# Writing the causal mask from ScalarE into one of two score banks, gate columns beside the values' weights, and earlier scatters, in a macaron block

## The chip, the cores and the metric

The kernel runs on one NeuronCore of a Trainium2 chip. The metric is the device time of one launch, in microseconds; the median of three runs of the kernel before is 755.56 us (753.05 to 756.52).

The core's engines run side by side, each in its own program order, and wait for each other by semaphores: TensorE (PE in the profile; its weight loads are PEld), VectorE (DVE), ScalarE (ACT), GpSimd (POOL) and SyncE (SP), which issues most of the DMAs. TensorE writes into eight banks of PSUM; the other engines read them.

## The reference

A block of three residual parts on x of 16 x 256 tokens with 256 features (float32). Cut to what matters:

```python
x = x + 0.5 * ffn(layernorm(x), gate_w, gate_up_proj, down_proj)
x = x + attn(layernorm(x), w_qkv, w_out)
x = x + 0.5 * ffn(layernorm(x), gate_w, gate_up_proj, down_proj)

def attn(x, w_qkv, w_out):          # 16 heads of 16
    q, k, v = (x @ w_qkv).reshape(b, s, 3, 16, 16)[:, :, 0], ...
    scores = einsum("bqhd,bkhd->bhqk", q / 4, k)
    scores = where(row >= column, scores, -1e10)
    return einsum("bhqk,bkhd->bqhd", softmax(scores), v).reshape(b, s, 256) @ w_out

def ffn(x, gate_w, gate_up_proj, down_proj):   # 16 experts, each token goes to 2
    p = sigmoid(x @ gate_w.T); p = p / sum(p)
    w, idx = top_k(p, 2); w = w / sum(w)
    y = for each expert: (silu(gate) * up) @ down
    return sum over the two experts of w * y
```

## The kernel before, in words

**Stages.** The first feed-forward part takes 0 to 200 us of the span: load, layer norm and routing up to 60, then 80 tiles of 128 gathered rows, each an expert's. Attention takes 200 to 590, in 16 batches (below: blocks) of 256 tokens. The second feed-forward part, 80 tiles again, ends at 757. Its routing and the scatter of its rows to the experts run inside attention: the 32 token tiles fall into three classes by `CUT = (0, 16, 28, 32)`, and each class is routed, placed and scattered by itself.

**The order of the attention.** Each engine has a table (`PE_TURN`, `ACT_TURN`, `DVE_TURN`, `POOL_TURN`, `SP_TURN`) of steps (offset, kind, number). `batches` (L400) runs through the table once a turn and calls each step for block turn + offset, so that several blocks overlap: while block b's scores are made, block b-1's exponentials run and block b+1's Q and K are made. The order on an engine is that of its table; semaphores hold a step until its inputs are there. Nothing else schedules.

**One block's attention.**
- NORM (L582) transposes the normalised rows, ScalarE copies them to `anT`. Q and K (L613) and V (L620) are products of `anT` with the weights. GATE (L589) makes the second feed-forward part's gate logits of the same rows, four products with `gwT_centred` into bank 4; two small activations (L747) carry them off.
- Q and K are each split into three bf16 parts (HI L766, MID L770 on ScalarE; LEFT L1014, LOW L1019 on VectorE), which SyncE's DMAs stack along the contraction (L551).
- SCORE (L635) comes in twelve units: units 0 to 3 are four heads by 128 queries and 128 keys, units 4 to 11 two heads by 128 and 256. Even units go to bank 3, odd ones to bank 4. Each ends with a product of `ident_b` and `future` (L638) that adds -1e30 to the keys after the query. VectorE then takes the row maxima (L1024). SCORE n waits until the maximum of unit n-2 is taken, which frees its bank. MAX (L643, L782, L1030) turns the maxima into three more rows of q.
- T (L660) makes the scores of the block before once more, transposed and with the maximum subtracted by those rows, in twelve units over banks 0 to 2. ScalarE takes the exponentials (L790), GpSimd zeroes the masked ones (L525), PV (L674) multiplies with the values, four times a block, into two halves of bank 7; ScalarE copies the result to `oT` (L778). The exponentials' buffers `pr0`, `pr1` are two deep by groups of three units: the first unit of a group waits for the PV two groups back.
- UN (L682), TR (L689) and PR (L694, 272 columns: 256 of the projection and 16 more of the gate's) finish the block; VectorE adds to x (L1047) and to the gate's logits (L1046).

**Routing and rows of the second part.** ODDS (L737) takes the exponential of the gate's logits. Class 0's routing steps (L809 on; the reciprocal is L815) run one or two at a time between maxima from block 8 on. Class 1's steps begin after the last block but one. `ROWS_AT` says after which exponentials ScalarE writes the normalised rows (L721); GpSimd scatters them with indirect DMAs (L468), two a token tile, from turn 13.

**Start.** VectorE fills the ones' rows of the third kT buffer (L1975) ahead of the first layer norm's statistics (L1720).

## Time and profile before

| | |
|---|---|
| median of 3 runs | 755.56 us (753.05 to 756.52) |
| the profiled execution's own time | 758.68 us |
| its span, first to last instruction | 756.9 us |
| TensorE busy, share of the span | 652.4 us, 86% |
| VectorE | 525.9 us, 69% |
| ScalarE | 419.7 us, 55% |
| GpSimd | 415.6 us, 55% |
| chain that ended last, by engine | PE 62%, DVE 18%, POOL 6%, DMA 5%, issue 4%, ACT 2% |

Some 1.8 us of the profiled execution lie outside the span; it is 3.1 us above the median. Busy shares are means over the three stages, and they hide what bounds one of them. The chain is followed back from the last instruction, at each step to what released it. In the chain a piece of TensorE stands where its result is out; in the timelines an instruction's time also holds its way through the engine, so neighbours on one engine overlap there, and the time that one takes of its engine's queue is the distance between two starts. The clock is the share of full speed that was granted to TensorE.

### The profile page before, as it was taken

The page shows a single profiled execution, that of the slowest core. Times are in us where ns is not written, and L with a number is a line of the kernel's source. Part 1 is how long each engine was busy: PE and PEld are TensorE (multiplying, and loading weights), DVE is VectorE, ACT ScalarE, POOL GpSimd, SP SyncE. Part 2 cuts the span into 40 slices and gives each one's busy share as a digit, 9 for nine tenths or more (in the row PEclk, how much of TensorE's full clock was granted, in tenths as well). Part 3 has the DMA queues.
Part 4 walks back from the last instruction along what each step waited for, and adds up shares of the span by engine and source line. Part 5 has one row for each costly group of instructions (what it writes and reads, how often), then busy time and mean ns, then how long its engine had stood idle before and what let it go on. Part 6 is the DMA issues. An engine that isn't in the chain of part 4 may idle for free.

```text
span 756.9 us, 17380 instructions
## 1 busy us (share of the span) xinstructions
PE 652.4 (86%) x5383; PEld 522.3 (69%) x5384; DVE 525.9 (69%) x1644; ACT 419.7 (55%) x1024; POOL 415.6 (55%) x557
## 2 busy tenths in 40 slices
PE   1738999999868999999999989999877697899990
PEld 1527989997746777677777756767553586899980
DVE  7888554443567788988777798886658663244887
ACT  1625567666324555565655536556666585477750
POOL 5214455677352455554444454335877687777661
PEclk9957999999999999999999989999997699899995
DMA  7793355667573444443334433234441534766988
GB/s 248 237 353 110 108 168 174 172 189 167 121 193 107 128 117 118 115 116 103 105 104 124 128 92 97 80 81 136 132 173 67 171 125 164 233 189 192 358 304 297
DMA packets 96920, 121.04 MB, mean 160 GB/s; under 512 B 12352, under 2 KB 83280, under 8 KB 96848
## 3 DMA queue, kind: packets, MB, share of 16 engines
q1 hardware_dynamic: 82992, 81.82, 35.8%
q0 software_dynamic: 13824, 38.29, 17.7%
q8 instruction: 39, 0.64, 0.4%
q14 instruction: 33, 0.27, 0.1%
q10 hardware_dynamic: 32, 0.02, 0.0%
HBM read 51.99 MB, written 38.34 MB: 119 GB/s over the span
## 4 chain that ended last, share of the span: by engine, by line
PE 62%; DVE 18%; POOL 6%; DMA 5%; issue 4%; ACT 2%; SPq 1%; DVEq 0%; POOLq 0%; ACTq 0%
PE bank L1212 8%; PE bank L1522 8%; PE bank L613 7%; PE bank L674 5%; PE bank L694 4%; PE bank L635 4%; DVE mx L1024 4%; PE bank L1529 4%; PE bank L620 4%; PE bank L1224 4%; PE bank L660 3%; PE bank L638 2%; DVE stats L1720 2%; PE bank L1513 2%; PE bank L1202 2%
## 5 line engine op out<-in xcount | busy, mean ns | idle before, releaser
L525 POOL TENSOR_SCALAR_AFFINE_SELECT pr<-pr 128x512 f32<-128x512 f32 x128 | 80.6, 653 | 127.7 <-ACT pr L790 127.2
L1024 DVE TENSOR_REDUCE mx<-bank 128x2 f32<-128x512 f32 (+1 forms) x192 | 127.4, 682 | 18.1 <-PE bank L638 16.8
L790 ACT ACTIVATE pr<-bank 128x512 f32<-128x512 f32 x192 | 105.3, 603 | 30.2 <-PE bank L660 15.7
L1362 POOL DMA_INDIRECT spare<-normed,source x80 | 76.8, 959 | 75.0 <-PE bank L1513 42.6
L1170 POOL DMA_INDIRECT returned<-shared,source x80 | 77.3, 966 | 31.0 <-DVE shared L1300 16.7
L1212 PE MATMUL bank<-xeT,shared 128*128 128x128 f32 x640 | 88.1, 282 | 4.0 <-ACT xeT L1265 4.0
L1522 PE MATMUL bank<-xeT,shared 128*128 128x128 f32 x640 | 87.0, 280 | 0.1
L1212 PEld LDWEIGHTS bank<-xeT,shared 128*128 128x128 f32 x640 | 81.2, 199 | 4.3 <-issue 4.2
L1522 PEld LDWEIGHTS bank<-xeT,shared 128*128 128x128 f32 x640 | 80.3, 197 | 0.6 <-issue 0.5
L432 POOL DMA_INDIRECT gathered_rows<-grouped,slot x64 | 67.1, 1048 | 14.9 <-issue 11.8
L1784 DVE TENSOR_TENSOR act_rows<-bank,act_rows 128x128 f32<-128x128 f32 x80 | 23.3, 292 | 61.7 <-ACT act_rows L1653 61.4
L1293 DVE TENSOR_TENSOR act_rows<-bank,act_rows 128x128 f32<-128x128 f32 x80 | 23.3, 291 | 59.9 <-ACT act_rows L1281 59.9
L613 PE MATMUL bank<-anT,wqk 128*128 128x256 f32 x256 | 62.3, 389 | 1.7 <-ACT anT L761 1.7
L674 PE MATMUL bank<-pr,v_sb 128*32 128x256 f32 (+1 forms) x1024 | 58.1, 347 | 5.6 <-POOL pr L525 5.6
L638 PE MATMUL bank<-future,ident_b 128*128 128x256 bf16 (+1 forms) x192 | 60.1, 313 | 0.0
L635 PE MATMUL bank<-shared 112*128 112x256 bf16 (+1 forms) x352 | 52.0, 251 | 8.5 <-DVE mx L1024 6.4
L613 PEld LDWEIGHTS bank<-anT,wqk 128*128 128x128 f32 x256 | 47.5, 195 | 8.1 <-ACT anT L761 2.5
L778 ACT COPY oT<-bank 128x256 f32<-128x256 f32 x64 | 23.9, 373 | 50.3 <-PE bank L674 50.1
L674 PEld LDWEIGHTS bank<-pr,v_sb 128*32 128x32 f32 x1024 | 27.6, 113 | 34.5 <-issue 15.7
L1224 PE MATMUL bank<-wd_sb,act_rows 128*128 x160 | 49.1, 389 | 1.6 <-DVE act_rows L1293 1.6
L1529 PE MATMUL bank<-wd_sb,act_rows 128*128 x160 | 48.9, 388 | 0.3
L1259 ACT COPY shared<-wgu_sb 128x512 f32 x80 | 48.8, 612 | 0.0
(344 smaller groups left out, 1466.0 us busy)
## 6 DMA issues: line engine op xcount, KB each, us to landing
shared<-parts SPq DMA_DIRECT2D x154, 128.0 KB
grouped<-pr SPq DMA_DIRECT2D x80, 132.0 KB
spare<-grouped SPq DMA_DIRECT2D x80, 132.0 KB, 2.5
spare<-parts SPq DMA_DIRECT2D x70, 128.0 KB
...
```

The lines of the kernel that those rows point to most:

```text
L525: nc.gpsimd.affine_select(out=m, in_=m, compare_op=ALU.is_ge, fill=0.0, base=0, pattern=[[0, 4], [1, P]], channel_multiplier=-1).then_inc( ...
L613: last = nc.tensor.matmul(dst[:, e * S:(e + 1) * S], wqk[:, c, x, e, :], anT[:, c, :], start=(c == 0), stop=(c == HC - 1))
L635: nc.tensor.matmul(dst[:, i * w:(i + 1) * w], q[0:ROWS, h0 + i, u * P:(u + 1) * P], k[0:ROWS, h0 + i, 0:w], start=(i == 0), stop=False, sk ...
L674: last = nc.tensor.matmul(bankC[j * VW:(j + 1) * VW, cols + kt * P:cols + S], v_sb[b % 2][:, kt, 4 * n + j, :], rhs, start=(kt == 0), stop ...
L790: nc.scalar.activation(dst.rearrange("p h n -> p (h n)"), bank[n % 3][:, :], ACT.Exp).then_inc(at["exp_ready"], 1)
L1024: nc.vector.tensor_reduce(mx[:, u, h0:h0 + nh], bank[3 + n % 2][:, :].rearrange("p (h k) -> p h k", h=nh), AX.X, ALU.max).then_inc(at["max ...
L1170: nc.gpsimd.indirect_dma_start(into, bass.IndirectOffsetOnAxis(idx[:, j:j + 1], 0), yl[j % PLACES_Y], None)\
L1212: last = nc.tensor.matmul(bank[2 + u][:, h * P:(h + 1) * P], wgu_l[u][:, c, h * I:(h + 1) * I], xeT[:, u, c, :], start=(c == 0), stop=(c = ...
L1224: nc.tensor.matmul(bank[6 + u][:, 0:H], hid[:, u, :], wd_sb[:, e, :], start=True, stop=True).then_inc(l["down_done"], 1)
L1362: nc.gpsimd.indirect_dma_start(xe[r], None, normed, bass.IndirectOffsetOnAxis(source[:, j:j + 1], 0)).then_inc(xe_loaded[r], 16)
L1522: last = nc.tensor.matmul(bank[2 + u][:, h * P:(h + 1) * P], wgu_tile[u][:, c, h * I:(h + 1) * I], xeT[:, u, c, :], start=(c == 0), stop=( ...
L1529: nc.tensor.matmul(bank[6 + u][:, 0:H], hid[:, u, :], wd_sb[:, e, :], start=True, stop=True).then_inc(s["down_done"], 1)
```

## The change

1. *Mask.* Odd score units (but unit 1 of block 0) get no mask product. ScalarE writes the mask of 512 columns into bank 4 (PRESET, a copy from SBUF), once the maximum of unit n-2 is taken, and the unit's products add onto it; they wait for the preset. `future` shrinks to 256 columns, half of them zero. 95 of 192 mask products go.
2. *Gate.* The 16 gate columns stand beside the 256 of `wv`; GATE is gone. V's halves go to two banks, the later half first, and ScalarE takes each with a copy and a small activation.
3. *Order.* TensorE's and ScalarE's tables are rearranged around it.
4. *Routing and scatters.* Class 0 is routed in fewer turns and its scatters begin at turn 12, step 8, so that all 32 run in the loop, where it was 30. Class 1's first 14 steps are drawn from block 14's ROUTE 4 to 7. Row writes move with them.
5. *Start.* The fill of kT's rows goes from VectorE to GpSimd; two copies on ScalarE go ahead of its wait for Q's and K's weights; block 0's MID Q and VectorE's LOW Q come sooner.

```diff
-        gwT_centred = xn[:, 1, 0:HC * E].rearrange("p (c e) -> p c e", e=E)
...
-        wv = sb("wv", [P, HC, H])
+        wv = sb("wv", [P, HC, H + E])
+        gwT_centred = wv[:, :, H:H + E]
...
-        future = sb("future", [P, 4, P], BF16)
+        future = sb("future", [P, 2 * P], BF16)
...
-        PE_TURN = [(-1, SCORE, 3), (-2, PASSED, 0), (-2, T, 5), (-2, T, 6), (-1, SCORE, 4), (-2, PV, 0), (-1, SCORE, 5),
-                   (-2, T, 7), (-2, T, 8), (-1, SCORE, 6), (-2, T, 9), (0, COUNT, 0), (-2, COUNT, 1), (-1, SCORE, 7), (-2, PV, 1),
-                   (-2, T, 10), (-2, T, 11), (-1, SCORE, 8), (-1, SCORE, 9), (-2, PV, 2), (0, V, 0), (-2, PV, 3),
-                   (-1, SCORE, 10), (1, NORM, 0), (-1, SCORE, 11), (-2, UN, 0), (-2, UN, 1), (1, Q, 0), (-1, MAX, 0), (-2, TR, 0), (1, K, 0),
-                   (1, GATE, 0), (-2, TR, 1), (-2, PR, 0), (-2, PR, 1), (0, SCORE, 0), (-1, T, 0), (0, SCORE, 1), (-1, T, 1),
+        PE_TURN = [(-2, T, 5), (-1, SCORE, 3), (-2, PASSED, 0), (-2, T, 6), (-1, SCORE, 4), (-2, PV, 0),
+                   (-2, T, 7), (-2, T, 8), (-1, SCORE, 5), (-1, SCORE, 6), (-2, T, 9), (0, COUNT, 0), (-2, COUNT, 1), (-2, PV, 1),
+                   (-1, SCORE, 7), (-2, T, 10), (-1, SCORE, 8), (-2, T, 11), (-1, SCORE, 9), (-2, PV, 2), (0, V, 0), (-2, PV, 3),
+                   (-1, SCORE, 10), (-1, SCORE, 11), (1, NORM, 0), (-2, UN, 0), (-2, UN, 1), (1, Q, 0), (-1, MAX, 0), (-2, TR, 0), (1, K, 0),
+                   (-2, TR, 1), (-2, PR, 0), (-2, PR, 1), (0, SCORE, 0), (-1, T, 0), (0, SCORE, 1), (-1, T, 1),
                    (-1, T, 2), (-1, T, 3), (0, SCORE, 2), (-1, T, 4)]
-        ACT_TURN = [(12, MID_Q, 0), (12, HI_K, 0), (10, T, 0), (10, T, 1), (10, T, 2), (10, T, 3), (10, ROW_L, 1), (10, T, 4),
-                    (10, T, 5), (10, T, 6), (10, PV, 0), (10, T, 7), (10, T, 8), (10, ROW_L, 2), (10, PV, 1), (10, T, 9),
-                    (9, ODDS, 0), (10, T, 10), (12, CC, 0), (10, T, 11), (10, PV, 2), (12, MID_K, 0), (10, PV, 3), (12, V, 0), (13, NORM, 0),
-                    (10, ROW_L, 3), (11, MAX, 0), (13, HI_Q, 0), (10, TR, 0), (10, TR, 1), (13, GATE, 0), (10, ROW_L, 4)]
+        ACT_TURN = [(12, MID_Q, 0), (12, HI_K, 0), (10, T, 0), (10, T, 1), (10, T, 2), (10, T, 3), (11, PRESET, 3), (10, ROW_L, 1), (10, T, 4),
+                    (10, T, 5), (10, T, 6), (11, PRESET, 5), (10, PV, 0), (9, ODDS, 0), (10, T, 7), (10, T, 8), (10, ROW_L, 2),
+                    (11, PRESET, 7), (10, PV, 1), (10, T, 9), (10, T, 10), (11, PRESET, 9), (12, CC, 0), (10, T, 11), (10, PV, 2), (12, MID_K, 0),
+                    (12, V, 1), (11, PRESET, 11), (10, PV, 3), (12, V, 0), (13, NORM, 0), (10, ROW_L, 3), (11, MAX, 0), (13, HI_Q, 0), (10, TR, 0), (10, TR, 1),
+                    (13, FIRST, 0), (10, ROW_L, 4), (12, PRESET, 1)]
...
+        def is_preset(b, n):
+
+            return n % 2 == 1 and (b > 0 or n > 1)
+
+        def presets_to(b, n):
+
+            return 6 * b + n // 2
...
-        SCATTER_FROM = 13
-        scattered_first = [0]
+        SCATTER_FROM, PLACED_AT = 12, 8
...
-                elif kind == GATE:
-                    pe.wait_ge(at["anT_ready"], b + 1)
-                    for u in range(2):
-                        for c in range(HC):
-                            last = nc.tensor.matmul(bank[4][:, u * E:(u + 1) * E], anT[:, c, u * P:(u + 1) * P], gwT_centred[:, c, :],
-                                                    start=(c == 0), stop=(c == HC - 1))
-                    last.then_inc(l["gate_done"], 1)
...
-                    after(pe, at["left_ready"], 2 * b + 1)
-                    for u in range(2):
+                    after(pe, at["left_ready"], 2 * b + 2)
+                    if b == COUNTED:
+                        pe.wait_ge(l["counts_ready"], 1)
+                    for u in (1, 0):
                         for c in range(HC):
-                            last = nc.tensor.matmul(bankB[:, u * H:(u + 1) * H], anT[:, c, u * P:(u + 1) * P], wv[:, c, :],
+                            last = nc.tensor.matmul((bankB, bankA)[u][:, 0:H + E], anT[:, c, u * P:(u + 1) * P], wv[:, c, :],
                                                     start=(c == 0), stop=(c == HC - 1))
-                    last.then_inc(at["v_done"], 1)
+                        last.then_inc(at["v_done"], 1)
...
+                    if is_preset(b, n):
+                        pe.wait_ge(l["preset"], presets_to(b, n))
+                        for i in range(nh):
+                            last = nc.tensor.matmul(dst[:, i * w:(i + 1) * w], q[0:ROWS, h0 + i, u * P:(u + 1) * P], k[0:ROWS, h0 + i, 0:w],
+                                                    start=False, stop=(i == nh - 1), skip_group_check=True)
+                        last.then_inc(at["score_done"], 1)
+                        return
+                    after(pe, at["max_ready"], 3 * G * b + n - 1)
                     for i in range(nh):
                         nc.tensor.matmul(dst[:, i * w:(i + 1) * w], q[0:ROWS, h0 + i, u * P:(u + 1) * P], k[0:ROWS, h0 + i, 0:w],
                                          start=(i == 0), stop=False, skip_group_check=True)
                     diag = dst[:, :].rearrange("p (h k) -> p h k", k=w)[:, :, u * P:(u + 1) * P]
-                    nc.tensor.matmul(diag, ident_b[:, :], future[:, 0:nh, :], start=False, stop=True,
+                    nc.tensor.matmul(diag, ident_b[:, :], future[:, P:2 * P].unsqueeze(1).broadcast_to([P, nh, P]), start=False, stop=True,
...
-        ROWS_AT = {(SCATTER_FROM - 1, 1): 1, (SCATTER_FROM - 1, 2): 1, (SCATTER_FROM - 1, 3): 1, (SCATTER_FROM - 1, 4): 1, (SCATTER_FROM, 1): 1, (SCATTER_FROM, 2): 1, (SCATTER_FROM, 3): 2, (SCATTER_FROM, 4): 1,
-                   (SCATTER_FROM + 1, 1): 1, (SCATTER_FROM + 1, 2): 1, (SCATTER_FROM + 1, 3): 2, (SCATTER_FROM + 1, 4): 1, (SCATTER_FROM + 2, 1): 1, (SCATTER_FROM + 2, 2): 1, (SCATTER_FROM + 2, 3): 4, (SCATTER_FROM + 2, 4): 3}
+        ROWS_AT = {(SCATTER_FROM - 1, 3): 2, (SCATTER_FROM - 1, 4): 2, (SCATTER_FROM, 4): 1,
+                   (SCATTER_FROM + 1, 1): 2, (SCATTER_FROM + 1, 2): 1, (SCATTER_FROM + 1, 3): 1, (SCATTER_FROM + 1, 4): 1,
+                   (B - 2, 1): 2, (B - 2, 2): 1, (B - 2, 3): 1, (B - 2, 4): 1, (B - 1, 1): 2, (B - 1, 2): 1, (B - 1, 3): 3, (B - 1, 4): 2}
...
+                elif kind == PRESET:
+                    if is_preset(b, n):
+                        u, h0, nh = score_of(n)
+                        after(act, at["max_ready"], 3 * G * b + n - 1)
+                        pattern = future[:, (1 - u) * P:2 * P]
+                        nc.scalar.copy(bank[4][:, :].rearrange("p (h k) -> p h k", h=nh),
+                                       pattern.unsqueeze(1).broadcast_to([P, nh, P * (u + 1)])).then_inc(l["preset"], 1)
...
-                    after(act, at["v_done"], b + 1)
-                    after(act, at["pv_done"], G * (b - 1))
-                    nc.scalar.copy(v_sb[b % 2][:, :, :, 0:D], bankB[:, :].rearrange("p (u h d) -> p u h d", u=2, d=D))\
-                        .then_inc(at["v_ready"], 1)
+                    after(act, at["v_done"], 2 * b + 2 - n)
+                    if n:
+                        after(act, at["pv_done"], G * (b - 1))
+                        act.wait_ge(at["deviation_ready"], b + 1)
+                    t, made = 2 * b + n, (bankB, bankA)[n]
+                    nc.scalar.copy(v_sb[b % 2][:, n, :, 0:D], made[:, 0:H].rearrange("p (h d) -> p h d", d=D)).then_inc(at["v_ready"], 1)
+                    nc.scalar.activation(prob[:, t, :], made[:, H:H + E], ACT.Identity, scale=mean[:, t:t + 1])\
+                        .then_inc(l["gated"], 1)
...
+        STEPS_AT.update({(CUT[1] // 2 + 2, n): 2 for n in (5, 7)})
+        STEPS_AT.update({(CUT[1] // 2 + 3, n): 2 for n in (1, 3)})
+        COUNTS_1 = {4: 3, 5: 3, 6: 4, 7: 4}
...
-            begun = ((LEFT_Q, 0), (MIX, 1), (LEFT_K, 0), (MOMENTS, 1), (LOW_Q, 0), (LOW_K, 0), (NORM, 1))
+            begun = ((LEFT_Q, 0), (LOW_Q, 0), (MIX, 1), (LEFT_K, 0), (LOW_K, 0), (MOMENTS, 1), (NORM, 1))
...
+                    if b == B - 2 and n in COUNTS_1:
+                        for _ in range(COUNTS_1[n]):
+                            next(routing[1])
+                    elif ROUTE_FROM <= (b, n) and b < B - 1:
...
+            scatter_up_to(max(CUT[1], scattered_rows[0] // TOPK + BEFORE_ROOT))
             root_l(pool, B - 1)
-            scatter_rows(CUT[1] + BEFORE_ROOT, CUT[2])
-            pool.wait_ge(l["slots_ready"], 3)
...
+            pool.wait_ge(att_consts, 4)
+            nc.gpsimd.memset(kT_words[2], TWO_ONES).then_inc(at["ones_set"], 1)
+            pool.wait_ge(at["ones_set"], 1)
...
+            nc.scalar.copy(part_rep[:, :, :], lane_h[:, :].unsqueeze(2).broadcast_to([P, P, PLACES])).then_inc(s["rep_ready"], 1)
+            nc.scalar.copy(tile_rep[:, :, :], tile_h[:, :].unsqueeze(2).broadcast_to([P, NE_T, PLACES])).then_inc(s["rep_ready"], 1)
             act.wait_ge(wqk_loaded, 16)
             for x in range(2):
                 for c in range(HC):
                     nc.scalar.activation(wqk[:, c, x, :, :].rearrange("p e (d h) -> p e d h", d=D),
                                          wqk_in[:, c, x * H:(x + 1) * H].rearrange("p (h e d) -> p e d h", e=2, d=D),
                                          ACT.Copy, scale=1.0 if x else 1.0 / float(D) ** 0.5).then_inc(at["wqk_ready"], 1)
-            nc.scalar.copy(part_rep[:, :, :], lane_h[:, :].unsqueeze(2).broadcast_to([P, P, PLACES])).then_inc(s["rep_ready"], 1)
-            nc.scalar.copy(tile_rep[:, :, :], tile_h[:, :].unsqueeze(2).broadcast_to([P, NE_T, PLACES])).then_inc(s["rep_ready"], 1)
...
-            nc.vector.memset(kT_words[2], TWO_ONES).then_inc(at["ones_set"], 1)
```

What the tables move shows in the instructions' order. TensorE, in an attention block, from score unit 3 to PV 0; L635 is a score unit and L638 its mask, L660 is T, L674 PV. Before:

```order
L635 MATMUL bank<-shared 128x128 x4
L638 MATMUL bank<-future,ident_b 128x512
L660 MATMUL bank<-shared 128x128 x4
L660 MATMUL bank<-shared 128x256 x2
L635 MATMUL bank<-shared 128x256 x2
L638 MATMUL bank<-future,ident_b 128x2x128
L674 MATMUL bank<-pr_0,v_sb 32x256 x4
L674 MATMUL bank<-pr_0,v_sb 32x128 x4
```

Now L635 is an odd score unit, L641 with L644 an even one with its mask, L666 is T and L680 PV. The rows from T 5 on:

```order
L666 MATMUL bank<-spare 128x128 x4
L635 MATMUL bank<-shared 128x128 x4
L666 MATMUL bank<-spare 128x256 x2
L641 MATMUL bank<-shared 128x256 x2
L644 MATMUL bank<-future,ident_b 128x2x128
L680 MATMUL bank<-pr_0,v_sb 32x256 x4
L680 MATMUL bank<-pr_0,v_sb 32x128 x4
```

T 5 has moved ahead of score unit 3, which has no mask product any more; score unit 4 keeps its own.

ScalarE, in the same block, from the first exponential on; L790 is an exponential, L778 the copy of a PV, L737 the odds. Before:

```order
L790 ACTIVATE pr_0<-bank 128x512 x3
L790 ACTIVATE pr_1<-bank 128x512 x3
L790 ACTIVATE pr_0<-bank 128x512
L778 COPY oT<-bank 128x256
L790 ACTIVATE pr_0<-bank 128x512 x2
L778 COPY oT<-bank 128x256
L790 ACTIVATE pr_1<-bank 128x512
L737 ACTIVATE prob<-prob,rstd 128x16 x2
L790 ACTIVATE pr_1<-bank 128x512 x2
L778 COPY oT<-bank 128x256
```

Now L809 is an exponential, L776 a preset, L797 the copy of a PV, L744 the odds:

```order
L809 ACTIVATE pr_0<-bank 128x512 x3
L809 ACTIVATE pr_1<-bank 128x512
L776 CAST bank<-future 128x512
L809 ACTIVATE pr_1<-bank 128x512 x2
L809 ACTIVATE pr_0<-bank 128x512
L776 CAST bank<-future 128x512
L797 COPY oT<-bank 128x256
L744 ACTIVATE prob<-prob,rstd 128x16 x2
L809 ACTIVATE pr_0<-bank 128x512 x2
L776 CAST bank<-future 128x512
L797 COPY oT<-bank 128x256
L809 ACTIVATE pr_1<-bank 128x512 x2
```

Presets 3, 5 and 7 stand in the queue between the exponentials, preset 5 behind the first exponential of the third group; the odds have moved ahead.

ScalarE further on in the block, where V is taken (L792 a half of V, L793 its gate columns, L751 the middle part of K, L770 the copy to `anT`), now:

```order
L751 CAST parts<-left 128x512
L792 COPY v_sb<-bank 128x16x16
L793 ACTIVATE prob<-bank,mean 128x16
L776 CAST bank<-future 128x512
L797 COPY oT<-bank 128x256
L792 COPY v_sb<-bank 128x16x16
L793 ACTIVATE prob<-bank,mean 128x16
L770 COPY anT<-bank 128x512
```

Preset 11 stands behind V's first half, and the copy of PV 3 behind it.

VectorE after the projection of the last block but one; L1047 and L1069 add the projection to x, L1720 and L1735 are its statistics, L814 to L818 and L833 to L836 the first steps of class 1's routing. Before:

```order
L1047 TENSOR_TENSOR x_sb<-bank,x_sb 128x256
L1720 BN_STATS stats<-x_sb 128x6 x2
L1054 BN_AGGR sums<-stats 128x2
L1055 BN_AGGR sums<-stats 128x2
L1056 TENSOR_SCALAR mean<-sums 128x2
L1057 TENSOR_SCALAR var<-sums 128x2
L814 TENSOR_SCALAR prob<-prob 128x192
L815 RECIPROCAL prob<-prob 128x192
L817 TENSOR_REDUCE top<-prob 128x12
L818 TENSOR_TENSOR shared<-prob,top 128x192
```

Now:

```order
L833 TENSOR_SCALAR prob<-prob 128x192
L834 RECIPROCAL prob<-prob 128x192
L836 TENSOR_REDUCE top<-prob 128x12
L1068 TENSOR_TENSOR prob<-bank,prob 128x16
L1069 TENSOR_TENSOR x_sb<-bank,x_sb 128x256
L1068 TENSOR_TENSOR prob<-bank,prob 128x16
L1069 TENSOR_TENSOR x_sb<-bank,x_sb 128x256
L1735 BN_STATS stats<-x_sb 128x6 x2
```

Three steps of the routing have moved ahead of the projection; the steps behind them still come after the block's mean and variance.

## Rows read from the trace of the kernel before

**Rows 1.** Windows: us, busy PE, PEld, DVE, ACT, POOL (x), PEclk, DMA share, GB/s.

```profile
239.96:429.70 189.74, 186.57 (x1768) 140.25 (x1765) 154.41 (x395) 110.62 (x257) 98.71 (x142) 1.00 0.43 115
429.70:456.52 26.82, 24.14 (x200) 16.73 (x199) 22.13 (x55) 12.51 (x29) 11.48 (x16) 0.87 0.34 91
456.52:479.31 22.79, 22.28 (x202) 15.86 (x201) 19.79 (x50) 12.80 (x30) 10.32 (x15) 1.00 0.38 101
525.40:545.50 20.10, 16.99 (x173) 11.45 (x171) 15.13 (x37) 15.01 (x33) 15.88 (x24) 1.00 0.50 148
```

**Rows 2.** Chain of waits, one attention block: start us, us, what.

```profile
344.51 0.80 PE bank L589 x8
...
347.41 0.22 PE bank L635 x4
347.63 0.22 PE bank L638
...
349.88 0.40 PE bank L635 x4
...
351.30 0.11 PE bank L638
351.41 0.79 PE bank L674 x16
...
355.96 0.79 PE bank L674 x16
356.75 1.92 PE bank L620 x8
358.68 0.79 PE bank L674 x16
...
359.90 0.44 PE bank L582 x4
...
360.67 0.87 PE bank L682 x8
```

**Rows 3.** ACT's timeline, the same block: start us, us, instruction [idle before <-releaser].

```profile
346.20 0.63 ACT L770 CAST parts<-left 128x512 bf16<-128x512 f32 x1
346.71 0.61 ACT L766 CAST parts<-bank 128x512 bf16<-128x512 f32 x1
348.11 3.25 ACT L790 ACTIVATE pr<-bank 128x512 f32<-128x512 f32 x6 [0.79 <-PE bank L660]
352.33 0.60 ACT L790 ACTIVATE pr<-bank 128x512 f32<-128x512 f32 x1 [0.97 <-PE bank L674]
352.82 0.37 ACT L778 COPY oT<-bank 128x256 f32<-128x256 f32 x1
353.07 1.10 ACT L790 ACTIVATE pr<-bank 128x512 f32<-128x512 f32 x2
...
355.58 0.50 ACT L737 ACTIVATE prob<-prob,rstd 128x16 f32<-128x16 f32 x2
355.97 1.08 ACT L790 ACTIVATE pr<-bank 128x512 f32<-128x512 f32 x2
```

**Rows 4.** Timelines of DVE at the start and of ACT in block 13.

```profile
5.49 1.76 DVE L1975 MEMSET spare<- 32x2048 f32 x1 [0.93 <-PE bank L1592]
...
534.71 0.83 ACT L721 ACTIVATE gathered_rows<-x_sb,offset,rstd 128x512 f32<-128x512 f32 x1
```

**Rows 5.** DVE's and PE's timelines, class 1's routing.

```profile
567.88 0.17 DVE L1046 TENSOR_TENSOR prob<-bank,prob 128x16 f32<-128x16 f32 x1 [1.77 <-PE bank L694]
...
570.84 1.35 DVE L815 RECIPROCAL prob<-prob 128x192 f32<-128x192 f32 x1
...
577.03 0.32 PE L559 MATMUL bank<-picks,tri 128*128 128x192 bf16 x1 [2.45 <-DVE picks L826]
```

**Rows 6.** Windows around TensorE's clock, columns as in rows 1.

```profile
433.04:439.86 6.82, 4.94 (x58) 3.09 (x55) 6.72 (x16) 4.54 (x9) 4.86 (x8) 1.00 0.15 39
439.86:446.68 6.82, 6.02 (x49) 2.93 (x47) 6.51 (x13) 2.23 (x6) 3.63 (x6) 0.50 0.38 103
...
552.50:566.20 13.70, 9.38 (x119) 5.94 (x115) 7.89 (x18) 8.63 (x19) 11.40 (x21) 1.00 0.34 124
```

94 lines of the change are left out of this document (38 added, 56 removed).

## The prediction, made before the changed kernel ran

> **What bounds the kernel now.** I read the mean busy time by stage first, then the chain of waits through one attention block, then ScalarE's timeline in the same block. [Rows 1] are to be read as one block against its stage: nine attention blocks without routing take 189.74 us, 21.08 us each, and TensorE is busy for 186.57 of them at the full clock. ScalarE is busy for 110.62, so by shares TensorE is the bound and ScalarE has 8.8 us free in a block. By that view alone, every product taken away is time won. The chain [rows 2] says where: nearly all of it is TensorE, and the gate (0.80), the mask products (0.22 for four heads, 0.11 for two) and the weighted values V (1.92) each stand on it.
>
> The shares hide that a block has two halves. From the first exponential (348.11) to the products PV 2 (355.96), 7.85 us, TensorE and ScalarE hand each other work: an exponential has to free a score bank, PV has to free a buffer for the next exponential. In those 7.85 us ScalarE runs ten exponentials of some 0.50 each (six in 3.25, two in 1.08), two copies of 0.25 (352.82 to 353.07) and the odds, two small exponentials, 0.39 together (355.58 to 355.97) [rows 3]: 5.9 us, so it has 1.9 us free there, and 0.97 of that is one wait for PV 0. Its other free time lies in the second half, where Q, K, V and the projection run. What the change gives to ScalarE it gives to the first half.
>
> **The change, part by part.**
>
> *Mask products out.* Of a block's twelve, six go: two of 0.22 and four of 0.11, 0.88 us of TensorE. *Gate out:* 0.80. *V with 272 columns instead of 256:* 1.92 x 16/256 = +0.12. If TensorE stayed the bound, a block would take 21.08 - 1.56 = 19.5 us.
>
> *Presets in.* Six copies of 128x512 from SBUF to PSUM. No such write stands in the trace of before. The nearest row is a cast of 128x512 from SBUF: 346.20 to the next start at 346.71, so 0.51 of the queue and 0.63 until the result is there [rows 3]; I take 0.51 and 0.61. Below, it costs no more than the copy of half the columns, 0.25; above, it does not overlap its neighbours, 0.63. ScalarE works in order, so each preset delays every exponential behind it, and a score product that waits for one restarts TensorE's pipe: 0.40 for a unit after a wait against 0.22 without (349.88 against 347.41 [rows 2]), after 0.04 of waking.
>
> I lay the new order out by hand, with zero at the first exponential:
> - T 0 to T 3 at 0, 0.50, 1.00, 1.50; preset 3 at 2.00, there at 2.61. TensorE: SCORE 3 until 2.61 + 0.44 = 3.05, T 6 (512 columns as a score unit has, 0.22) to 3.27, SCORE 4 with its mask to 3.60, PV 0 to 4.39. T 6's exponential needs PV 0 and starts at 4.5 (after PV 0 ends at 352.20 it started at 352.33).
> - Preset 5 now stands behind T 6: 5.00. Copy of PV 0 5.51, odds 5.76, T 7 6.15, T 8 6.65, preset 7 7.15, copy of PV 1 7.66, T 9 7.91, T 10 8.41, preset 9 8.91, there at 9.52. SCORE 9 ends at 9.96 and PV 2 starts.
>
> Before, PV 2 started at 7.85: **+2.1**. TensorE, which has less to do, waits about 0.8 us before each of SCORE 3, 5, 7 and 9.
>
> From PV 2 on TensorE's own order sets the time again: V +0.12. Then a wait that is new: V 1's copy needs PV 3 of the block two before, the one that has just run, and preset 11 stands behind V 1. So after PV 3: 0.1, V 1 0.25 + 0.20 (half of the odds' 0.39), preset 0.61, SCORE 11 0.44, NORM 0.44: UN starts 2.04 after PV 3's end. Before it was 360.67 - 359.47 = 1.20: **+0.84**. The gate's **-0.80** comes through whole, since there TensorE waits for nobody. Sum of a block: 2.1 + 0.12 + 0.84 - 0.80 = +2.26, so 23.3 us. With the cheapest preset, 0.25, four on the path ahead of PV 2 and one behind give back 5 x 0.25: +1.0; with 0.63 it is +2.6. Nine blocks: **+20.3** (9 to 23).
>
> The Trainium skill says of this write (ScalarE: Activation LUTs, section "Step-by-step: what each stage is for") that ScalarE reaches PSUM sooner than SBUF, and gives 186 ns + 0.833 ns a column for an operation with immediate operands, of which 93 ns overlap: 0.52 us of the queue for 512 columns as an estimate, which agrees with the 0.51 of the row. The first rule would put the result below 0.61; no row here shows by how much. The sum above uses neither.
>
> *Routed blocks.* In the blocks from 429.70 on, the routing's steps run on VectorE between the maxima. Block 456.52 to 479.31 took 22.79 with VectorE busy for 19.79 [rows 1]. Blocks of 23.3 leave it 3.5 us free, so I expect most of the steps to fit, some to delay a maximum and with it a preset: +1.0 each for three. The first routed block took 26.82 with VectorE at 22.13 and a stretch at the lower clock; routing that is packed tighter there neither saves nor adds: 0. Together **+3** (0 to 6).
>
> *Last blocks.* At 525.40 to 545.50 GpSimd is at 15.88 of 20.10 and TensorE at 16.99: scatters share the bound. Two scatters fewer remain at the end, and two row writes (0.83 each [rows 4]) now sit among the exponentials of blocks 13 and 14 where one sat. The handshake lengthens these three blocks too, but they had slack on TensorE: **+2** (-2 to 6).
>
> *Start.* The fill of 32x2048 on VectorE, 1.76 us [rows 4], stands ahead of the layer norm's first statistics there; on GpSimd it runs in time that was free: **-1.8** (0 if the statistics then wait for x to land). Attention's first scores wait for Q and K to be stacked by DMA, and the casts that feed these come sooner by the gate, 0.80, and its two small activations, which I cost like the odds, 0.39: **-1.2** (-3 to 0). The first block's scores have no exponentials to hide behind: odd units add a preset to the loop product, maximum, product: **+2** (0 to 4).
>
> *Tail.* Three steps of the second routing go ahead of the last projection, into VectorE's 1.77 us idle; the reciprocal is 1.35: **-1.4** [rows 5]. The other eleven steps to the picks stay where they were, and TensorE waits for them as before.
>
> Sum: 20.3 + 3 + 2 - 1.8 - 1.2 + 2 - 1.4 = +22.9 on the profiled execution's 758.68, 781.6. That execution lies 3.1 above the median of 755.56, so on the median's scale the forecast is 755.56 + 22.9, **778.5 us**.
>
> **Rivals.**
> 1. *The clock falls too.* In 433.04 to 439.86 TensorE was busy 4.94 of 6.82 at the full clock, and the next 6.82 us were at half [rows 6]. Blocks with four waits of 0.8 in their first half look like that: about 70% busy. Against it, 552.50 to 566.20 was at 9.38 of 13.70, 68%, and kept the full clock. The block that holds the half-clock stretch (1.2 of 2.4 GHz) took 26.82, the one after it 22.79 [rows 1]; if half of these 4.0 us is the clock's, and eleven of the blocks lose as much, that is +22 on top: 800 us. Chance 0.17. The Trainium skill (TensorE: Matmul & The Clock Gate, section "A second HAM failure mode: psum-queue depth-cycling") tells of a kernel whose short idles between groups of matmuls let the clock swing; of the two rows above, the first goes with it and the second against it.
> 2. *TensorE's sum comes through.* If presets hid in ScalarE's free 8.8 us, each of nine blocks would give 1.56: -14, with start and tail (-4.4) about 737 us, **faster**. The point that decides: whether preset 9 is there when TensorE comes to SCORE 9, some 7.3 us after the first exponential. ScalarE's own work ahead of that is eleven exponentials, three presets and the 0.61 of the fourth, two copies and the odds, 8.5 us without any wait. Chance 0.08.
> 3. *It cancels.* Presets at 0.25 (+9), routing hidden wholly and the last blocks -2, start and tail -4.4: +2.6, 758 us. Chance 0.09.
>
> **Numbers.** The forecast, a slower kernel by presets on ScalarE's path, has 0.66, its own range 764 to 791. A measurement of this kernel tells about 0.5% (3.8 us) from no change. Faster 0.08 (rival 2), same 0.09 (rival 3), slower 0.83 (forecast and rival 1). The range 760 to 801 leaves out rival 2, half of rival 3 and the upper part of rival 1.
>
> **What would show it.** In a plain block: a period near 23.3; TensorE's busy time down to about 19.5 and idle ahead of the odd score products, released by ScalarE's preset; ScalarE without a gap between T 7 and T 11; preset 11 behind V 1 and a wait of SCORE 11 for it; presets spaced at 0.51. The granted clock at 1.00 through the blocks tells the forecast from rival 1. The start should show VectorE's statistics 1.8 us sooner. A period of 21 or less would make the hand-laid order wrong, and the first thing to look at would be the presets' spacing, then whether T 6's exponential still waits for PV 0.

## The result, and the profile after

The changed kernel takes 782.97 us (median of 9 runs, 782.02 to 786.13) against 757.0 (10 runs of the kernel before, 753.05 to 758.79): ratio 1.0351, 95% interval 1.033 to 1.0372, slower by 26.0 us. The forecast was 778.5 in 760 to 801. Of the 4.5 us between them, 1.4 are the starting point's: the prediction went from 755.56, the median of the kernel before in its first three runs. The other 3.1 lie in the terms.

Where the time came from shows in the starts of a few steps on TensorE, in us from the span's start; the last column is the term of the prediction for the step from the line above:

| mark | before | change | difference | this step | forecast |
|---|---|---|---|---|---|
| end of the first feed-forward part | 201.35 | 199.06 | -2.29 | -2.29 | -1.8 |
| SCORE 0 of block 0 | 222.21 | 218.71 | -3.50 | -1.21 | -1.2 |
| Q of block 2 (block 0's scores are over) | 234.07 | 232.61 | -1.46 | +2.04 | +2 |
| PR of block 8 (plain blocks) | 429.74 | 447.89 | +18.15 | +19.61 | +20.3 |
| PR of block 12 (routed blocks) | 525.35 | 547.70 | +22.35 | +4.20 | +3 |
| PR of block 15 (last blocks) | 589.15 | 616.29 | +27.14 | +4.79 | +2 |
| end of the span (tail) | 756.89 | 782.77 | +25.88 | -1.26 | -1.4 |

Windows of the profile after, a plain block, the first and second routed one and the first of the last three (us, busy PE, PEld, DVE, ACT, POOL, PEclk, DMA share, GB/s), which answer to [rows 1]:

```profile
377.07:400.58 23.51, 20.36 (x186) 14.37 (x185) 18.82 (x45) 15.39 (x36) 11.07 (x16) 1.00 0.38 104
447.89:475.00 27.11, 22.34 (x186) 15.09 (x185) 22.67 (x55) 15.69 (x36) 11.43 (x16) 0.94 0.32 89
475.00:498.82 23.82, 20.86 (x188) 14.56 (x187) 19.91 (x50) 15.91 (x37) 10.00 (x15) 1.00 0.36 97
547.70:571.84 24.14, 18.81 (x166) 11.74 (x164) 13.86 (x33) 17.73 (x40) 16.62 (x25) 0.93 0.42 128
```

A plain block takes 23.51 us where it took 21.08. TensorE does less and is idle for 3.2 us of it, at the full clock; ScalarE has 3.1 us more to do. The chain of waits through that block, to be held against [rows 2], says in what order:

```profile
379.78 0.69 ACT pr L809 x2
...
381.85 0.50 ACT bank L776
382.35 0.05 issue
382.39 0.40 PE bank L635 x4
...
383.50 0.83 PE bank L680 x16
...
384.42 0.60 ACT pr L809
385.02 0.49 ACT bank L776
...
388.96 0.51 ACT bank L776
389.47 0.05 issue
389.52 0.39 PE bank L635 x2
389.91 0.79 PE bank L680 x16
390.70 2.05 PE bank L621 x8
...
393.63 0.18 ACT v_sb L792
...
394.17 0.50 ACT bank L776
394.67 0.05 issue
394.72 0.39 PE bank L635 x2
395.11 0.44 PE bank L588 x4
395.55 0.87 PE bank L688 x8
```

Before, this stretch of the chain was TensorE's but for 0.04 us. Now it runs through ScalarE from the first exponential (379.78) to SCORE 9 (389.52): preset 3, SCORE 3, PV 0 (383.50), the exponential that waited for PV 0 (384.42), preset 5 behind it, and so on to preset 9. From PV 2 on (389.91) TensorE has it, until V 1's copy and preset 11 come in between. ScalarE's timeline of the same block, the counterpart of [rows 3]:

```profile
381.70 0.63 ACT L776 CAST bank<-future 128x512 f32<-128x512 bf16 x1
382.22 1.12 ACT L809 ACTIVATE pr<-bank 128x512 f32<-128x512 f32 x2
384.42 0.60 ACT L809 ACTIVATE pr<-bank 128x512 f32<-128x512 f32 x1 [1.08 <-PE bank L680]
384.91 0.59 ACT L776 CAST bank<-future 128x512 f32<-128x512 bf16 x1
...
387.05 0.61 ACT L776 CAST bank<-future 128x512 f32<-128x512 bf16 x1
387.56 0.40 ACT L797 COPY oT<-bank 128x256 f32<-128x256 f32 x1
...
393.63 0.37 ACT L792 COPY v_sb<-bank 128x256 f32<-128x256 f32 x1 [1.97 <-PE bank L621]
```

A preset takes 0.52 of the queue (381.70 to 382.22). And in the view of waits of the block, the odd score units (engine, what waited, for what: us, times, longest):

```profile
PE bank L635 <- ACT bank L776: 3.1, 5, 0.8
```

At the start VectorE's first statistics begin at 5.57, where they began at 7.88 behind the fill. The second group then waits for x and begins at 10.92, where it began at 11.79, so that 0.9 us of the lead are left:

```profile
5.57 2.69 DVE L1735 BATCH_NORM_STATS2 stats<-x_sb 128x6 f32<-128x256 f32 x8
...
10.92 2.71 DVE L1735 BATCH_NORM_STATS2 stats<-x_sb  x8 [1.54 <-DMA x_sb<-in_L_attn_x_dram]
```

TensorE's first score unit, before and in the change, stands so:

```profile
222.21 0.38 PE L635 MATMUL bank<-shared 112*128 112x128 bf16 x4 [1.44 <-DMA shared<-parts]
```

```profile
218.71 0.39 PE L641 MATMUL bank<-shared 112*128 112x128 bf16 x4
```

And the projection of block 14 and the product of class 1's picks behind it, the counterpart of [rows 5]:

```profile
592.59 3.67 PE L700 MATMUL bank<-wout_sb,attT 128*128 128x272 f32 x8
...
602.91 0.32 PE L567 MATMUL bank<-picks,tri 128*128 128x192 bf16 x1 [0.75 <-DVE picks L845]
```

### The profile page after: what moved, and what is told of

Same layout as the page of the kernel before. It is cut to its first block, busy times and chain, and to the rows that moved or that the text cites. A ratio compares the mean times of both kernels' runs of the same rounds, so it can differ in the third digit from the quotient of the medians.

```text
span 782.8 us, 17017 instructions
## 1 busy us (share of the span) xinstructions
PE 641.0 (82%) x5160; PEld 501.2 (64%) x5161; DVE 540.3 (69%) x1643; ACT 468.1 (60%) x1135; POOL 416.0 (53%) x558
## 4 chain that ended last, share of the span: by engine, by line
PE 50%; DVE 16%; ACT 16%; issue 7%; POOL 6%; DMA 5%; DVEq 0%; SPq 0%; ACTq 0%
PE bank L1537 7%; ACT pr L809 7%; PE bank L612 7%; PE bank L1224 6%; PE bank L621 4%; ACT bank L776 4%; PE bank L700 4%; PE bank L1544 3%; POOL grouped L477 3%; PE bank L1236 3%; PE bank L680 3%; DVE mx L1046 3%; PE bank L635 2%; PE bank L1528 2%; PE bank L1214 2%
## 5 line engine op out<-in xcount | busy, mean ns | idle before, releaser
L533 POOL TENSOR_SCALAR_AFFINE_SELECT pr<-pr 128x512 f32<-128x512 f32 x128 | 84.3, 676 | 128.1 <-ACT pr L809 127.4
L809 ACT ACTIVATE pr<-bank 128x512 f32<-128x512 f32 x192 | 105.0, 608 | 25.3 <-PE bank L680 12.6
L441 POOL DMA_INDIRECT gathered_rows<-grouped,slot x64 | 63.0, 984 | 14.8 <-issue 14.5
L776 ACT CAST bank<-future 128x512 f32<-128x512 bf16 x95 | 57.4, 604 | 7.0 <-DVE mx L1046 6.9
L680 PE MATMUL bank<-pr,v_sb 128*32 128x256 f32 (+1 forms) x1024 | 57.9, 346 | 1.6 <-POOL pr L533 1.1
L635 PE MATMUL bank<-shared 112*128 112x128 bf16 (+1 forms) x172 | 25.9, 253 | 34.4 <-ACT bank L776 34.3
L666 PE MATMUL bank<-shared 115*128 115x128 bf16 (+1 forms) x352 | 47.2, 249 | 3.5 <-ACT pr L809 1.7
L1271 ACT COPY shared<-wgu_sb 128x512 f32 x80 | 48.9, 613 | 0.1
L1678 ACT COPY shared<-wgu_sb 128x512 f32 x80 | 48.7, 610 | 0.0
```

What stands on the lines that cost most here:

```text
L533: nc.gpsimd.affine_select(out=m, in_=m, compare_op=ALU.is_ge, fill=0.0, base=0, pattern=[[0, 4], [1, P]], channel_multiplier=-1).then_inc( ...
L680: last = nc.tensor.matmul(bankC[j * VW:(j + 1) * VW, cols + kt * P:cols + S], v_sb[b % 2][:, kt, 4 * n + j, :], rhs, start=(kt == 0), stop ...
L776: nc.scalar.copy(bank[4][:, :].rearrange("p (h k) -> p h k", h=nh), pattern.unsqueeze(1).broadcast_to([P, nh, P * (u + 1)])).then_inc(l["p ...
L809: nc.scalar.activation(dst.rearrange("p h n -> p (h n)"), bank[n % 3][:, :], ACT.Exp).then_inc(at["exp_ready"], 1)
```

## The experiments

Blocks below are plain ones, from one PR to the next in the trace; ratios are to runs of the kernel before on the same chip. The edits are cut to the lines that matter.

**No presets.** `is_preset` says no, so each odd unit has its mask product again:

```diff
-            return n % 2 == 1 and (b > 0 or n > 1)
+            return False
```

> The change without its presets: odd score units get their mask product back, everything else (order, gate columns, routing, scatters, start) as in the change. Theory, that presets in ScalarE's queue lengthen the first half of a block: the plain block falls from 23.51 us to about 20.9 (TensorE's own work 20.4, and what the wait of V 1 for PV 3 leaves), so some 2.6 us in nine blocks and about 1 us in each of the six later ones: 783 - 23 - 6, about 754 us (748 to 759). Rival, that the new order or the halved V costs the time: the block stays above 22.5 us, the time above 772. With the theory, the first exponential to PV 2 takes about 7.9 us as before the change; with the rival it stays near 10.

Measured: 744.07 us, ratio 0.9825 (0.9785 to 0.9864): **faster than both kernels**, by 12 us than before (the interval leaves open whether it is 2%), and faster than the theory's 748 to 759. The block takes 20.84 us, and first exponential (383.40) to PV 2 (391.46) is back to 8.06. The window of a plain block, ScalarE's timeline and the chain of that kernel:

```profile
359.86:380.70 20.84, 20.73 (x193) 14.88 (x192) 17.76 (x45) 12.47 (x30) 11.22 (x16) 1.00 0.44 117
```

```profile
383.40 3.22 ACT L809 ACTIVATE pr<-bank 128x512 f32<-128x512 f32 x6 [1.12 <-PE bank L666]
```

```profile
391.46 0.79 PE bank L680 x16
```

So the presets cost 39 us in all, and the rest of the change gains. The later blocks gave back more than I expected: from PR 8 to PR 12 this kernel takes 91.9 us (change 99.8, before 95.6), from PR 12 to PR 15 61.4 (68.6 and 63.8). That is 2.0 and 2.4 us a block, against 2.7 in a plain one. The 2.4 is no clean price of the presets: in the last three blocks the granted clock was 0.93, 0.99 and 0.64 in the change's trace, and 1.00, 1.00 and 0.84 here.

**Preset 11 ahead of V 1.**

```diff
-                    (12, V, 1), (11, PRESET, 11), (10, PV, 3), (12, V, 0),
+                    (11, PRESET, 11), (12, V, 1), (10, PV, 3), (12, V, 0),
```

> The change with one step moved: ScalarE writes preset 11 ahead of V 1, not behind it. Theory, that V 1 holds preset 11 because V's buffer has to wait for PV 3: SCORE 11 finds its preset there, and a plain block falls by 0.7 to 0.8 us to about 22.8; 14 blocks, so about 783 - 10 = 773 us (770 to 776). Rival, that SCORE 11 waits for the maxima or that NORM takes over the wait at once (its bank is free only when V 1 is copied): the block loses under 0.3 us, the time stays above 779.

Measured: 773.8 us, 1.0234 (1.0195 to 1.0274); the block 22.91, shorter by 0.60 where the theory had 0.7 to 0.8. Of the 0.83 us that the stretch behind PV 3 had grown by, 0.60 came back; the time is as the theory had it.

**The gate as before.** The kernel before with five presets a block and the change's tables, GATE behind K, V in one copy, unit 1 with its mask product (shown against the change's tables):

```diff
-                   (-2, TR, 1), (-2, PR, 0),
+                   (1, GATE, 0), (-2, TR, 1), (-2, PR, 0),
...
-                    (12, V, 1), (11, PRESET, 11), (10, PV, 3), (12, V, 0),
+                    (11, PRESET, 11), (10, PV, 3), (12, V, 0),
```

> The kernel before with presets for units 3, 5, 7, 9 and 11 and the change's order of TensorE's and ScalarE's tables; the gate's products, V in one copy, routing, scatters and the start are as before; unit 1 keeps its mask product. It tells what the gate columns beside V's weights are worth. Theory: the gate's 0.80 us comes back, and the wait of preset 11 behind V 1 (0.84) goes, so that a plain block takes 23.5 us again, as in the change; with the start's 2 us and the tail's 1.2 back, 786 us (782 to 791). Rival, that the gate's columns are a gain of their own in the change: 24.2 us a block and above 792.

Measured: 783.17 us, 1.0347 (1.0308 to 1.0386); the block 23.36. With the gate's 0.80 us and a mask product (0.22) more on TensorE the block is not longer than the change's 23.51: in the change, what the gate columns save is spent on the wait of preset 11 behind V 1.

**The start alone.** The fill on GpSimd and the two copies ahead of the wait for weights, in the kernel before.

```diff
+            nc.gpsimd.memset(kT_words[2], TWO_ONES).then_inc(at["ones_set"], 1)
...
-            nc.vector.memset(kT_words[2], TWO_ONES).then_inc(at["ones_set"], 1)
```

> The kernel before with two of the start's edits alone: the fill of kT's ones on GpSimd, and two copies on ScalarE ahead of its wait for the weights of Q and K. Theory: the first feed-forward part ends about 2.3 us sooner than at 201.35, as it did in the change (199.06), and the whole follows: 757.0 - 2.3, about 754.7 us. Rival, that the gain in the change came from x landing sooner in that execution: it ends at 201 and the time is the same. The difference is 0.3%, at the edge of what five rounds tell; the trace's end of the first part decides.

Measured: 754.65 us, 0.9982 (0.9957 to 1.0007). The first transposes of attention start at 199.34 (before 202.02, change 199.76). The interval holds 1, so the times alone do not show a gain; the traces do: with the new start the transposes begin at 198.4 to 200.5 in all twelve kernels that have it, with the old one at 202.0 and 202.3.

**Routing and scatters as before.** The tables of steps and rows, and the scatters' start, of the kernel before; the rest as in the change.

```diff
-        SCATTER_FROM, PLACED_AT = 12, 8
+        SCATTER_FROM, PLACED_AT = 13, 0
...
-        COUNTS_1 = {4: 3, 5: 3, 6: 4, 7: 4}
```

> The change with part 4 undone: class 0's and class 1's routing steps, the row writes and the start of the scatters as before; presets, gate columns, order and start as in the change. Theory, that the presets and not the moved routing lengthen the later blocks: from the projection of block 8 to that of block 12 it takes 98 to 101 us (99.8 in the change, 95.6 before), from there to block 15's 67 to 70 (68.6, 63.8), and the tail behind it is 1.2 to 1.5 us longer than the change's 166.5, near the 167.7 of before; time 783 to 787 us. Rival, that the moved row writes and routing steps cost the later blocks: they fall by 3 us or more together, time below 781.

Measured: 785.16 us, 1.0364 (1.0338 to 1.0389), not to be told from the change. PR 8 to PR 12 took 98.9 us, PR 12 to PR 15 65.4, the tail 167.8. The tail is as long as the theory had it, but that does not show what the moved routing is worth: in the two other kernels with the old routing, the gate as before and the start alone, it took 165.8 and 166.9, and in the ten with the new one 165.3 to 166.8. The last blocks fell below the expected 67, at a granted clock of 1.00, 0.99 and 0.71; what the moved routing and the earlier scatters cost there is not settled, since the whole is the same.

**Half presets.** Only the diagonal's columns are written; the other 256 of units 5, 7, 9 and 11 are left as they were:

```diff
-                        nc.scalar.copy(bank[4][:, :].rearrange("p (h k) -> p h k", h=nh),
-                                       pattern.unsqueeze(1).broadcast_to([P, nh, P * (u + 1)])).then_inc(l["preset"], 1)
+                        nc.scalar.copy(bank[4][:, :].rearrange("p (h k) -> p h k", h=nh)[:, :, u * P:(u + 1) * P],
+                                       future[:, P:2 * P].unsqueeze(1).broadcast_to([P, nh, P])).then_inc(l["preset"], 1)
```

> The change with presets that write only the columns of the causal diagonal, 256 instead of 512 for units 5, 7, 9 and 11. It leaves out the zeroing of the other 256 columns, onto which the products then add what the bank held. Theory, that a preset costs its place in ScalarE's queue: 0.25 instead of 0.51 and a result some 0.2 sooner, 4 x 0.25 on the path: a plain block of 22.5 us instead of 23.51, time 783 - 9 - 4 = 770 us (766 to 773). Rival, that a write into PSUM costs a fixed time or that only the handshake with TensorE counts: above 23.2 us a block, above 779.

Measured: 769.89 us, 1.0164 (1.0137 to 1.0191); the block 22.65. A plain block of that kernel:

```profile
372.77:395.43 22.66, 20.37 (x186) 14.31 (x185) 18.69 (x45) 14.53 (x36) 11.32 (x16) 1.00 0.40 108
```

All presets of that kernel and of the change, each by its line (count: duration in ns, least, median, greatest; first and last start; forms):

```profile
L775 ACT CAST bank<-future x95: 376/387/633, 221.1 to 573.3; 128x256 f32<-128x256 bf16 x64, 128x512 f32<-128x512 bf16 x31
```

```profile
L776 ACT CAST bank<-future x95: 582/596/655, 220.7 to 587.1; 128x512 f32<-128x512 bf16 x95
```

Four writes cheaper by 0.21 each shorten the block by 0.86: the price goes through to the block one for one.

**A candidate without presets.** The change with TensorE's and ScalarE's tables of before (less GATE, V 1 and V 0 where V stood) and NORM moved:

```diff
-                   (-1, SCORE, 10), (1, NORM, 0), (-1, SCORE, 11), (-2, UN, 0), (-2, UN, 1),
+                   (-1, SCORE, 10), (-1, SCORE, 11), (-2, UN, 0), (1, NORM, 0), (-2, UN, 1),
```

> A candidate that should beat both: the change without presets, with the order of TensorE's and ScalarE's tables as before the change (less GATE; V 1 and V 0 where V stood), and one step moved: NORM between UN 0 and UN 1, so that its transposes do not wait for V 1 to free its bank. Theory: TensorE's own sum comes through, 21.08 - 0.80 + 0.12 = 20.4 us in a plain block against 20.84 in the kernel without presets; 14 blocks x 0.4, so 744 - 6 = 738 to 742 us. Rival: the maxima on VectorE or ScalarE's exponentials bound the block at 20.8 as well, time 744 or more.

Measured: 746.63 us, 0.9849 (0.9827 to 0.987); the block 20.87. Faster than before, but my 20.4 did not come. In its chain Q waits for the copy of NORM's transposes (397.29, 0.59 us), which only UN 1 covers; 0.2 us of it are left over. The rival's number came, but not its bound: neither VectorE nor an exponential of ScalarE stands on that chain, and TensorE was busy for 20.59.

**Two presets where ScalarE is free.** Units 11 and 1 alone, in that candidate:

```diff
-                    (12, MID_K, 0), (10, PV, 3),
+                    (12, MID_K, 0), (11, PRESET, 11), (10, PV, 3),
...
-                    (13, FIRST, 0), (10, ROW_L, 4)]
+                    (13, FIRST, 0), (10, ROW_L, 4), (12, PRESET, 1)]
```

> The candidate with presets for units 11 and 1 alone, put where ScalarE is free: 11 ahead of PV 3's copy, 1 at the end of its turn. Theory, that a preset costs by its place: ScalarE has 2 us free there, the two mask products (0.22 + 0.11) go from TensorE, and a block is 0 to 0.3 us shorter than the candidate's, 20.1 to 20.4; time 0 to 4 us below it. Rival, that any preset lengthens the loop of product, maximum and product: a block longer by 0.3 or more.

Measured: 754.85 us, 0.996 (0.9945 to 0.9976); the block 21.29, longer by 0.42. The theory missed; the rival's number came. The chain goes through VectorE, where one small instruction is slow; VectorE's and GpSimd's timelines:

```profile
389.94 0.59 DVE L1077 TENSOR_SCALAR mean<-sums 128x2 f32<-128x2 f32 x1
```

```profile
389.29 1.22 POOL L532 TENSOR_SCALAR_AFFINE_SELECT pr<-pr 128x512 f32<-128x512 f32 x2 [8.25 <-ACT pr L808]
```

It takes 0.18 in the candidate, where it falls on the end of the first of two masks; here it starts just after the second has begun (389.88) and ends with it, at 390.5. TensorE's SCORE 4 waits 0.38 us for the maximum behind it.

**The mean later.** The same with AGG moved on VectorE:

```diff
-(18, SCORE, 1), (16, AGG, 0), (18, SCORE, 2),
+(18, SCORE, 1), (18, SCORE, 2), (16, AGG, 0),
```

> The two-presets kernel with one step of VectorE moved: AGG (the block's mean and variance, four small instructions) behind the maximum of unit 2, where it stood ahead of it. In the two-presets kernel the mean took 0.59 us instead of 0.18 and ended with GpSimd's second mask of the exponentials (389.29 + 1.22 = 390.51), and TensorE's SCORE 4 waited 0.38 us for the maximum behind it. Theory, that the mean was held by GpSimd's mask and that this wait is what made the block 21.28 us: the maximum comes 0.8 us sooner, SCORE 4 doesn't wait, and the two mask products that were saved show: 20.87 - 0.33, about 20.5 us a block and 743 us (740 to 747). Rival, that presets for units 11 and 1 cost by themselves: the block stays above 21.0 us, the time above 750.

Measured: 754.33 us, 0.997 (0.995 to 0.9991); the block 21.22. The mean takes 0.17 again and SCORE 4 waits no more, so that wait was what I took it for. But the block gained only 0.07, and the theory's 20.5 did not come: now MIX, which combines the gathered rows, takes 1.51 + 1.25 us instead of 0.97 + 0.87, and PV 2 waits for masks that GpSimd began late.

**Joined orders.** The candidate with NORM ahead of both UN and V 1's copy ahead of PV 3's.

```diff
-(-2, UN, 0), (1, NORM, 0), (-2, UN, 1)
+(1, NORM, 0), (-2, UN, 0), (-2, UN, 1)
...
-(10, PV, 3), (12, V, 1), (12, V, 0)
+(12, V, 1), (10, PV, 3), (12, V, 0)
```

> The candidate without presets, with the second half of a block in the change's order (NORM ahead of both UN; V 1 copied ahead of PV 3) and the first half in the order of before. From the end of PR to PV 2 the candidate took 8.56 us and the kernel without presets 8.76; from PV 2 to the next end of PR they took 12.31 and 12.08. Theory, that the halves are independent: 8.56 + 12.08 = 20.64 us a block against 20.87 and 20.84, so 3 us less than 746.6 and about as fast as the kernel without presets, 741 to 745. Rival, that the order of one half moves the other's wait: 20.8 or more.

Measured: 744.61 us, 0.9837 (0.9812 to 0.9862); the block 20.64, to the hundredth what the two halves add up to, with TensorE busy for 20.56: the theory held. The whole is not to be told from the kernel without presets.

**Joined orders with two presets**, and AGG behind the maximum of unit 2.

> The joined orders with presets for units 11 and 1 and the mean behind the maximum of unit 2. Theory, that a preset in ScalarE's free time gives TensorE its mask product back: 20.64 - 0.33 = 20.3 us a block, 4 us less than the joined orders, 737 to 741 us. Rival, that VectorE's loop of maxima bounds the start of a block, so that no mask product saved there shows: 20.6 us or more, no less than the joined orders.

Measured: 747.62 us, 0.9891 (0.9863 to 0.992); the block 20.98, longer by 0.34 than without presets: the theory missed. MIX again, in VectorE's and GpSimd's timelines of this kernel:

```profile
391.88 1.51 DVE L1008 SCALAR_TENSOR_TENSOR mix<-gathered_rows,weight,x_sb 128x256 f32<-128x256 f32 x2
393.31 1.25 DVE L1013 SCALAR_TENSOR_TENSOR x_sb<-gathered_rows,weight,mix 128x256 f32<-128x256 f32 x2
```

```profile
390.21 1.46 POOL L440 DMA_INDIRECT gathered_rows<-grouped,slot  x1 [0.17 <-issue]
391.69 1.42 POOL L532 TENSOR_SCALAR_AFFINE_SELECT pr<-pr 128x512 f32<-128x512 f32 x2
```

and in those of the first candidate, where it falls between two pairs of masks:

```profile
391.10 0.97 DVE L1008 SCALAR_TENSOR_TENSOR mix<-gathered_rows,weight,x_sb 128x256 f32<-128x256 f32 x2
391.99 0.87 DVE L1013 SCALAR_TENSOR_TENSOR x_sb<-gathered_rows,weight,mix 128x256 f32<-128x256 f32 x2
```

```profile
390.16 1.23 POOL L532 TENSOR_SCALAR_AFFINE_SELECT pr<-pr 128x512 f32<-128x512 f32 x2
...
392.76 1.22 POOL L532 TENSOR_SCALAR_AFFINE_SELECT pr<-pr 128x512 f32<-128x512 f32 x2 [0.26 <-ACT pr L808]
```

**MIX later.** One more step moved, behind the maximum of unit 8.

```diff
-(17, SCORE, 7), (20, MIX, 0), (17, SCORE, 8), (16, ROUTE, 1)
+(17, SCORE, 7), (17, SCORE, 8), (20, MIX, 0), (16, ROUTE, 1)
```

> The joined orders with presets for units 11 and 1, and one more step of VectorE moved: MIX (four operations of two or three inputs each from SBUF) behind the maximum of unit 8, where it stood ahead of it. In that kernel MIX took 2.69 us (391.88 to 394.56) beside GpSimd's masks of 391.69 to 393.11, against 1.76 in the candidate, where it fell between two pairs of masks; the mask pair took 1.42 instead of 1.22 and started 0.7 late, and PV 1 waited for it. Theory, that VectorE and GpSimd hold each other up there and that this is what the two saved mask products were lost to: MIX starts at about 392.5, when those masks are over, takes 1.8 us, and the block falls from 20.98 to 20.4 or 20.5 us; time 741 to 744 us. Rival, that presets cost by themselves or that the collision only moves to the next pair of masks: 20.8 us a block or more, 746 us or more.

Measured: 752.67 us, 0.9959 (0.9938 to 0.998); the block 21.13. The second branch of the rival: the collision moved to the next pair of masks. MIX's first half is quick now and no PV waits (the PV that waited before is PV 2; the expectation names PV 1). But MIX's second half takes 2.09 us; preset 11 waits for the maximum behind it, V 1 stands behind preset 11, and NORM waits for V 1:

```profile
394.44 2.09 DVE L1013 SCALAR_TENSOR_TENSOR x_sb<-gathered_rows,weight,mix 128x256 f32<-128x256 f32 x2
```

```profile
394.62 1.24 POOL L532 TENSOR_SCALAR_AFFINE_SELECT pr<-pr 128x512 f32<-128x512 f32 x2
```

So no run shows presets in ScalarE's free time without such a collision, and what they cost there by themselves stays open.

## Why the prediction came out, point by point

- **Presets in ScalarE's queue.** The step on which the forecast rests held. From first exponential to PV 2: 10.13 us measured, 9.96 by hand, 7.85 before. The half presets show that the price goes through nearly one for one, the kernel without presets that the rest of the change slows this stretch by no more than 0.2 (8.06). The Trainium skill's rule (ScalarE: Activation LUTs, section "Step-by-step: what each stage is for") that ScalarE reaches PSUM sooner than SBUF agrees in sign: 0.596 against the 0.63 of the cast into SBUF in [rows 3], worth 0.03 us a preset, though the two differ in the type that they read as well. The 186 ns + 0.833 ns a column that the prediction quotes from the Trainium skill stand in another section of that page ("What ACT_TABLE_LOAD costs"); the estimate made from them, 0.52 us of the queue, is what a preset took.
- **V 1, PV 3 and preset 11.** UN started 2.03 us after PV 3's end at 393.52, forecast 2.04. Moving the preset gave 0.60 back, and the kernel with the old gate agrees that this wait and the gate's gain cancel. The block's sum, 2.28 + 0.13 + 0.83 - 0.80 = 2.44, is the measured 23.51 - 21.08; forecast was 2.26.
- **The nine plain blocks**, +20.3, came to +19.6, since one of them had taken 22.29 us before already, and the first, from Q of block 2 to PR 0, grew by 1.1 only. So a block that was forecast too small by 0.2 and two that grew less made up for each other.
- **The routed blocks**, +3, came to +4.2: +0.3 in the first, where none was forecast, and +1.0, +1.8 and +1.1 in the others, forecast +1.0 each. The granted clock of the first was 0.94, 0.87 before.
- **The last blocks**, +2, came to +4.8. This is the term that was mis-sized most. In the change's trace the granted clock there was 0.93, 0.99 and 0.64, before it was 1.00, 0.92 and 0.72. Three other kernels with five presets or more (preset 11 first, the gate as before, the routing as before) took 65.8, 66.2 and 65.4 us for them, +1.6 to +2.4 against before. So the forecast has the size of those three; how much of the change's further 2 to 3 us is the clock's and how much the moved routing's is not shown. That these blocks had slack on TensorE did not spare them: the presets stand between the exponentials there too (576.90 to 587.13).
- **Start, -1.8:** measured -2.3, and not by the working alone. VectorE began 2.3 us sooner, but its second group waited 1.54 for x, so that both bounds came true in part: at the first gathered rows TensorE was 1.1 us ahead (58.49 against 59.59). Most of the other 1.2 came in the last tiles, where its waits for gathered rows were shorter. The size holds: the twelve traces with the new start begin attention's transposes 1.5 to 3.9 us sooner than the two with the old one.
- **Attention's first scores, -1.2:** measured -1.2, by another path. Counted from the end of the first part, block 1's transposes came 1.2 us later than before, as VectorE now makes LOW Q and LOW K ahead of that block's statistics. From there to SCORE 0 it was 2.4 us shorter: the gate's 0.80 is gone, and so are the 1.44 of waiting for the DMA. That the two add up to the forecast is luck.
- **First block, +2:** measured +2.0, and TensorE waited for four presets there, as the prediction has it.
- **Tail, -1.4:** measured -1.3, and that is luck. The three steps stand ahead of the projection of block 14, not of the last one, so what they give comes behind PR 14 and counts among the last blocks. There the product of the picks followed PR 14 by 10.32 us, before by 10.37: in the change the projection itself ran at a granted clock of 0.56 and took 3.67 us instead of 2.10. In the six kernels with the moved steps whose projection took 2.10 it was 8.8, so that there the steps are worth 1.6 at the picks. The tail's own length varies by 2.5 us among the kernels of this study (165.3 to 167.8), and no run ties its 1.3 to the change.
- **TensorE's busy time** was to be 19.5 a block and is 20.4. The page's count takes in the filling of the pipe at each restart (0.40 for a unit against 0.22), and five waits at 0.18 make 0.9, which is the difference; this is a reckoning, no run separates it. The candidate's 20.4 fell short likewise: without a preset TensorE was busy for 20.59, and 20.64 was the shortest block that I reached.
- **Rivals.** The clock stayed at 1.00 in the plain blocks with TensorE busy for 20.36 of 23.51; the lower level stands for a part of the first routed block (0.94), as before (0.87), and of the last blocks. The faster rival needed preset 9 to be there 7.3 us after the first exponential; it came at 9.69. The third rival, that it cancels, needed presets at 0.25; they took 0.52 of the queue.
